# A Pool queue in which each turn's gather is issued ahead of its scatter, in a decoder layer with a routed expert stage

## The chip, the core and the metric

The kernel runs on one core of one Trainium2 chip. The metric is the device time of one execution in microseconds, the median of several runs. TensorE (PE) multiplies, VectorE (DVE) and ScalarE (ACT) work element by element, GpSimd (Pool) here issues the indirect DMAs, and SyncE (SP) issues the plain ones.

## What is computed

One decoder layer on 1024 tokens of width 256, in float32: layer norm and self-attention with 32 query and 8 key heads, layer norm and a small cross-attention, then layer norm and a mixture of experts, each with a residual. The change lies in the last of them. Cut to what matters, the reference is:

```python
scores = sigmoid(xf @ gate_w.T)                    # 1024 tokens, 16 experts
idx = top_k(masked(scores + expert_bias), 4)       # four experts for each token, out of two groups of four
w = take(scores, idx); w = w / sum(w)
h = silu(xf @ w1[e]) * (xf @ w3[e])                # 256 -> 176, for each expert e
y = sum over the four experts of w * (h @ w2[e])   # 176 -> 256
z = (silu(xf @ sw1) * (xf @ sw3)) @ sw2            # shared expert, for every token
return x + y + z
```

## The kernel before, in words

Attention and cross-attention take the first 290 us or so; the change doesn't touch them. In the routed expert stage the 4096 (token, expert) pairs are sorted by expert and cut into `NB` = 47 blocks of 128 rows. Each block belongs to one expert. Here G(n) is the gather that brings the 128 rows of block n from the table `tab` (`token_rows` in the trace) into a place in SBUF, and S(b) is the scatter that writes the 128 result rows of block b to their places in `rows` (`expert_rows` in the trace). Both are indirect DMAs that Pool issues, one after the other, from one program: `rows_in` (L941) and `rows_out` (L947).

Gathers have 15 places: `first_rows` holds `ahead` = 6 blocks, once each, and a ring of `ring` = 9 further places (`rows_in`, `f_xn`, `xq`, `wx` in the trace) is used again and again. G(0) to G(14) are issued first, in one go. The 32 others, G(15) to G(46), are spread over the turns of a loop over b = 0 to 46: turns 2 to 5, 7 to 10, 12 to 15 and so on up to 37 to 40 have a gather each, every fifth turn has none. Before such a gather Pool waits until TensorE has transposed block n - 9, whose place it takes (`b_xT`). Before S(b) Pool waits until ACT has copied the result rows of block b to SBUF (`b_y`).

A block goes through the engines so. TensorE, in step i of its loop: `up(i)` (the rows of block i times w1 and w3), `gated_T(i-1)` (a transposition), `down(i-2)` (times w2), `rows_T(i+2)` (L1835: waits until G(i+2) has landed, then transposes its rows). All of it is in this order, so a late gather holds TensorE at `rows_T`. ACT, in the same step: `silu(i)`, `h_high(i-1)`, `rows_ready(i-2)` (L1139, the copy to `rows_out`, called y(b) below), `x_high(i+2)` (L1123). The copy y(b) writes one of three buffers, so it waits until S(b-3) has landed (`b_out`). DVE: `gated(i)`, `h_low(i-1)`, `x_low(i+2)`, and in the first twelve steps `weight_low` (L1320), which splits the weights of a later expert, in four instructions of 304 columns.

At the end SP loads the result rows back as four tensors of 1 MB, `ranked_rows` (L880): load r waits until S(0) to S(43 + r) have landed, and DVE adds them, weighted, to the output (L1533), which SP stores.

Of the kernel before, what the change touches and what calls it, by code (L numbers as in the profile page):

```python
# [74 lines left out]
def bc(ap, axis, n):  # L75

    a = ap.unsqueeze(axis)
    shape = list(a.shape)
    shape[axis] = n
    return a.broadcast_to(shape)  # L80
# [130 lines left out]
def norm_power(nc, pool, tiles, n, mhalf, tmp, s_var, s_pow):  # L211

    part = slice(tiles.start, tiles.stop)
    pool.wait_ge(s_var, n + 1)
    nc.gpsimd.tensor_tensor(tmp[:, 1, part], tmp[:, 0, part], mhalf[:, 0:len(tiles)], ALU.pow).then_inc(s_pow, 1)
# [320 lines left out]
def attention_phase(nc, com, X, QR, KR, V, ident, staged, kept, s_first, s_qk, s_vb, s_wo, mask, ident_b, d, tab, rows,  # L536
# [11 lines left out]
    with ExitStack() as ctx:  # L548
        k = Kit(nc, ctx)

        Q, _, v_mem, KB, VB = staged
        xnT, wv = kept
        Q = [x[:].rearrange("p (a n) -> p a n", a=2) for x in Q]
# [41 lines left out]
        def rows_at(b):  # L595
            return first_rows[:, b, :] if b < ahead else row_slots[(b - ahead) % ring]
# [176 lines left out]
        def landing(b):  # L773
            if b < ahead:
                return b_in[b // 2], 2
            return b_in[ahead // 2 + (b - ahead) % ring], (b - ahead) // ring + 1
# [11 lines left out]
        def cross_exps(i, n):  # L788
            return XE_last if is_last(i, n) else XE
# [4 lines left out]
        def cross(i, r, distance):  # L794


            n, rest = divmod(r - distance, 4)
            if rest or (isinstance(i, int) and not 0 <= 2 * i + n < NT):
                return None
            return n  # L800
# [4 lines left out]
        def tile(t):  # L805
            return divmod(t, 2)
# [80 lines left out]
        @block.gpsimd  # L887
        def _(pool):
            def probs(i, q):
                pool.wait_ge(s_inv, 8 * i + q + 1)  # L890
                e = EX[:, q % 4, :, :].rearrange("p x (g s) -> p (x g) s", g=2)
                nc.gpsimd.tensor_tensor(e, e, bc(ri[:, q % 4, :], 2, SEQ), ALU.mult).then_inc(s_norm, 1)  # L892

            def cross_probs(i, n):
                pool.wait_ge(x_inv, 2 * i + n + 1)
                xe = cross_exps(i, n)
                nc.gpsimd.tensor_tensor(xe, xe, bc(xri[:], 2, SEQ), ALU.mult).then_inc(x_prob, 1)

            def cross_power(i, n):
                pool.wait_ge(x_var, 2 * i + n + 1)  # L900
                nc.gpsimd.tensor_tensor(rs[:, 1:2], rs[:, 0:1], com.mhalf[:, 0:1], ALU.pow).then_inc(x_pow, 1)

            def power(g):
                norm_power(nc, pool, com.groups[g], g, com.mhalf, com.tmp, com.s_var, com.s_pow)

            def step(i, r):
                if isinstance(i, int) and 8 * i + r == X_KV - 2:
                    nc.gpsimd.memset(kbx, 0.0).then_inc(x_zero, 1)
                    nc.gpsimd.memset(vbx, 0.0).then_inc(x_zero, 1)
                q = r - 1  # L910
                if steps.live(i, q):
                    probs(i, q)
                n = cross(i, r, X_SUM)
                if n is not None:
                    cross_probs(i, n)
                n = cross(i, r, X_VAR)
                if n is not None:
                    cross_power(i, n)

            nc.gpsimd.memset(v_mem[1][:], 0.0).then_inc(s_vzero, 1)  # L920
            steps.run(pool, step)
            power(0)
            cross_power(*tile(NT - 2))
            cross_probs(*tile(NT - 3))
            cross_power(*tile(NT - 1))
            cross_probs(*tile(NT - 2))
            cross_probs(*tile(NT - 1))
            nc.gpsimd.memset(sel[:, NT, :], 0.0)
            nc.gpsimd.memset(ones[:], 1.0)
            pool.wait_ge(s_res, NT)  # L930
            for c in cum:
                nc.gpsimd.memset(c[:, :, 0:8], 0.0)
            nc.gpsimd.memset(hs[:, :, SH:NSC * P], 0.0)
            nc.gpsimd.memset(hb[:, :, INTER:2 * P], 0.0).then_inc(s_zero, 1)
            power(1)
            power(2)

            def rows_in(b):
                if b >= ahead + ring:
                    pool.wait_ge(b_xT, b - ring + 1)  # L940
                nc.gpsimd.indirect_dma_start(  # L941
                    out=rows_at(b), out_offset=None, in_=tab,
                    in_offset=bass.IndirectOffsetOnAxis(ap=src_i[:, 1, b:b + 1], axis=0)).then_inc(landing(b)[0], 16)

            def rows_out(b):
                pool.wait_ge(b_y, b + 1)
                nc.gpsimd.indirect_dma_start(  # L947
                    out=rows, out_offset=bass.IndirectOffsetOnAxis(ap=dst_i[:, b:b + 1], axis=0),
                    in_=yb[:, b % 3, :], in_offset=None, bounds_check=TOPK * T - 1, oob_is_err=False
                ).then_inc(b_out[b % 3], 16)  # L950

            pool.wait_ge(com.s_tab, 48)
            pool.wait_ge(s_src, 1)
            for b in range(ahead + ring):
                rows_in(b)
            pool.wait_ge(s_dst, 1)
            coming = iter(range(ahead + ring, NB))
            for b in range(NB):
                rows_out(b)
                if b >= 2 and (b - 2) % 5 < 4:  # L960
                    for n in itertools.islice(coming, 1):
                        rows_in(n)
            assert next(coming, None) is None

        @block.scalar
# [571 lines left out]
        def _(pe):  # L1537
# [157 lines left out]
            def normed_T(g):  # L1695
                tiles = com.groups[g]
                pe.wait_ge(f_xn, tiles.stop)
                for kc, (dst, _) in enumerate(transposed(g)):
                    for q in range(len(tiles)):
                        last = nc.tensor.transpose(dst[:, q * P:(q + 1) * P], xns[g][:, q, kc * P:(kc + 1) * P],  # L1700
                                                   ident[:])
                last.then_inc(f_tr, 1)
# [300 lines left out]
```

## Time and profile before

| | us |
|---|---|
| median of 3 runs (463.68 to 467.1) | 465.29 |
| the profiled execution, its own time | 465.37 |
| its span (first to last instruction) | 463.6 |
| first scatter to last scatter issued by Pool | 326.66 to 442.54 |
| last gather issued by Pool | 429.84 |
| last DVE addition ends | about 461 |

Times in the views are microseconds from the start of the span. A row of a timeline gives start, duration, engine, line, operation, output<-input, and in brackets how long its engine had been idle and what ended that. For an indirect DMA of Pool the duration is the time in which Pool issues it; the transfer ends later, and the landing times are counted from the start of the issue.

### The profile page before, as it was taken

How to read it: one execution, taken by the hardware profiler on the slowest of the kernel's cores; microseconds unless marked ns; L12 is line 12 of the kernel's file. 1: busy time of each engine (PE TensorE's matmuls, PEld its weight loads, DVE VectorE, ACT ScalarE, POOL GpSimd, SP SyncE). 2: the span in 40 equal slices, each digit the busy share in tenths (PEclk: the TensorE clock that was granted, in tenths of full speed). 3: DMA queues.
4: the chain of work that ended last, by engine and by line, in shares of the span. 5: the costliest groups of instructions: out<-in, count | busy, mean ns of one | idle time of the engine just before them, and what ended most of it. 6: DMA issues, size and time to landing. Idle time of an engine off the chain costs nothing.

```text
span 463.6 us, 8413 instructions
## 1 busy us (share of the span) xinstructions
PE 392.8 (85%) x2500; PEld 344.9 (74%) x2515; DVE 347.3 (75%) x772; ACT 196.6 (42%) x468; POOL 212.8 (46%) x204
## 2 busy tenths in 40 slices
PE   1999999789999999999985677897998999987800
PEld 1788887679989898898873457895887899876700
DVE  6899995977788879898777789867986654433337
ACT  2111133444555554564654343245864555543400
POOL 4299995324223233231322100057687777776420
PEclk9999999999999999999999788799999999999965
DMA  4332313655535244110134160019612333223176
GB/s 147 136 138 69 87 31 86 144 138 135 114 75 116 66 98 110 45 29 0 43 107 204 65 243 1 0 57 372 220 60 99 94 104 84 74 65 75 37 227 226
DMA packets 39715, 48.92 MB, mean 106 GB/s; under 512 B 22172, under 2 KB 30751, under 8 KB 39424
## 3 DMA queue, kind: packets, MB, share of 16 engines
q1 hardware_dynamic: 35168, 38.10, 28.2%
q0 software_dynamic: 4512, 10.37, 7.4%
q8 instruction: 19, 0.31, 0.3%
q14 instruction: 16, 0.13, 0.1%
HBM read 29.57 MB, written 8.26 MB: 82 GB/s over the span
## 4 chain that ended last, share of the span: by engine, by line
PE 37%; DVE 22%; issue 9%; POOL 7%; DMA 6%; ACT 2%; DVEq 0%; SPq 0%; POOLq 0%; ACTq 0%
PE ps_scores L1555 5%; PE ps_outT L1577 4%; POOL expert_rows L947 3%; PE ps_y L128 2%; PE ps_y L129 2%; PE ps_y L130 2%; PE ps_scores L128 2%; DMA ranked_rows<-expert_rows 2%; PE ps_probsT L1565 2%; DMA expert_rows<-rows_out,row_target 2%; PE ps_x_out L1610 2%; DVE probabilities L1197 1%; DVE row_max L1193 1%; PE ps_scores L130 1%; PE ps_scores L129 1%
## 5 line engine op out<-in xcount | busy, mean ns | idle before, releaser
L892 POOL TENSOR_TENSOR probabilities<-probabilities,row_inv 128x512 f32<-128x512 f32 x32 | 34.1, 1066 | 102.7 <-DVE row_inv L1205 102.7
L947 POOL DMA_INDIRECT expert_rows<-rows_out,row_target x47 | 49.8, 1059 | 23.1 <-issue 11.9
L969 ACT ACTIVATE probabilities<-probabilities 128x512 f32<-128x512 f32 x32 | 20.2, 632 | 62.2 <-DVE probabilities L1197 62.2
L128 PE MATMUL ps_y<-wo_hi,out_T_hi 128*128 128x256 f32 x128 | 40.2, 314 | 0.0
L129 PE MATMUL ps_y<-wo_lo,out_T_hi 128*128 128x256 f32 x128 | 36.1, 282 | 0.0
L130 PE MATMUL ps_y<-wo_hi,out_T_lo 128*128 128x256 f32 x128 | 36.0, 282 | 0.0
L1577 PE MATMUL ps_outT<-probs_T,v_blocks 128*128 128x256 f32 x128 | 33.8, 386 | 1.8 <-DVE out_T_lo L1174 1.8
L1555 PE MATMUL ps_scores<-k_blocks,q_tile 128*128 128x128 f32 x256 | 33.7, 275 | 1.5 <-DMA q_tile<-q_rotated 0.6
L1555 PEld LDWEIGHTS ps_scores<-k_blocks,q_tile 128*128 128x128 f32 x256 | 33.9, 193 | 1.4
L1174 DVE TENSOR_TENSOR out_T_lo<-ps_outT,out_T_hi 128x512 fp32r<-128x512 f32 x32 | 22.0, 688 | 14.7 <-ACT out_T_hi L982 14.6
L1193 DVE TENSOR_REDUCE row_max<-ps_scores 128x8 f32<-128x512 f32 x32 | 21.9, 685 | 7.6 <-PE ps_scores L1555 7.4
L128 PEld LDWEIGHTS ps_y<-wo_hi,out_T_hi 128*128 128x128 f32 x128 | 24.3, 190 | 2.7 <-issue 2.3
L941 POOL DMA_INDIRECT first_rows<-token_rows,row_source x6 | 6.4, 1064 | 42.6 <-DVE row_source L1467 41.1
L1577 PEld LDWEIGHTS ps_outT<-probs_T,v_blocks 128*128 128x128 f32 x128 | 21.8, 190 | 5.0 <-issue 2.9
L1320 DVE TENSOR_TENSOR experts<-expert_raw,experts 128x304 fp32r<-128x304 f32 (+1 forms) x52 | 25.1, 539 | 0.0
L129 PEld LDWEIGHTS ps_y<-wo_lo,out_T_hi 128*128 128x128 f32 x128 | 24.3, 190 | 0.4
L476 DVE TENSOR_TENSOR q_tile<-ps_transposed,cos_sin 128x1024 f32<-128x1024 f32 x20 | 23.6, 1215 | 1.4 <-PE ps_transposed L130 1.4
L130 PEld LDWEIGHTS ps_y<-wo_hi,out_T_lo 128*128 128x128 f32 x128 | 24.3, 190 | 0.0
L1197 DVE TENSOR_TENSOR probabilities<-ps_scores,row_max 128x512 f32<-128x512 f32 x32 | 22.1, 691 | 1.1
L1565 PE MATMUL ps_probsT<-ident,probabilities 128*128 128x128 f32 x128 | 19.5, 275 | 3.0 <-POOL probabilities L892 2.8
L128 PE MATMUL ps_scores<-experts,rows_T_hi 128*128 x48 | 17.8, 372 | 4.6 <-issue 4.0
L1202 DVE TENSOR_REDUCE row_sum<-probabilities 128x8 f32<-128x512 f32 x32 | 21.6, 675 | 0.0
(335 smaller groups left out, 1291.5 us busy)
## 6 DMA issues: line engine op xcount, KB each, us to landing
expert_raw<-in_experts SPq DMA_DIRECT2D x16, 608.0 KB, 7.2
q_tile<-q_rotated SPq DMA_DIRECT2D x64, 128.0 KB, 2.3
ranked_rows<-expert_rows SPq DMA_DIRECT2D x4, 1024.0 KB, 6.9
w_raw<-in_wqk SPq DMA_DIRECT2D x10, 256.0 KB, 2.8
wo_raw<-in_wo SPq DMA_DIRECT2D x2, 1024.0 KB, 5.2
k_blocks<-k_rotated SPq DMA_DIRECT2D x64, 32.0 KB, 1.9
v_blocks<-v SPq DMA_DIRECT2D x32, 64.0 KB, 2.2
x<-in_x SPq DMA_DIRECT2D x4, 256.0 KB, 3.5
```

The costliest lines, as they stand in the source:

```text
L128: pe.matmul(out, w[0][w_sl], x[0][x_sl], start=first, stop=False)
L129: pe.matmul(out, w[0][w_sl], x[1][x_sl], start=False, stop=False)
L130: return pe.matmul(out, w[1][w_sl], x[0][x_sl], start=False, stop=last)
L476: last = nc.vector.tensor_tensor(pr[a].rearrange("p m (b s) -> p m b s", s=SEQ), bc(ps[:, a, :].rearrange("p (b s) -> p b s", s=SEQ), 1, 2 ...
L892: nc.gpsimd.tensor_tensor(e, e, bc(ri[:, q % 4, :], 2, SEQ), ALU.mult).then_inc(s_norm, 1)
L947: nc.gpsimd.indirect_dma_start(out=rows, out_offset=bass.IndirectOffsetOnAxis(ap=dst_i[:, b:b + 1], axis=0), in_=yb[:, b % 3, :], in_offse ...
L1193: nc.vector.tensor_reduce(mx[:, r % 2, :], part, AX.X, ALU.max).then_inc(s_max, 1)
L1197: nc.vector.tensor_tensor(EX[:, r % 4, :, :].rearrange("p x (g s) -> p (x g) s", g=2), part, bc(mx[:, r % 2, :], 2, SEQ), ALU.subtract).th ...
L1320: last = nc.vector.tensor_tensor(com.W[:, lo], com.raw[e][:, j * n:(j + 1) * n], as_f32(com.W[:, hi]), ALU.subtract)
L1555: last = nc.tensor.matmul(ps_s[r % 2][:, x * P:(x + 1) * P], Q[ring][:, gh, m0:m0 + P], KB[ring][:, gh, s, b, :], start=False, stop=x == 3)
L1565: last = nc.tensor.transpose(ps_p[:, x * P:(x + 1) * P], EX[:, q % 4, x, :], ident[:])
L1577: last = nc.tensor.matmul(ps_o[:, x * 2 * P:(x + 1) * 2 * P], VB[ring][:, b, 2 * x + gh, :], PT[:, q % 2, x, :], start=True, stop=True)
```

## The change

In a turn that has a gather, the gather is now issued ahead of the scatter of the same turn. Which turns have one, which block it brings, the place that it fills and what each of the two waits for are as before.

```diff
             for b in range(NB):
-                rows_out(b)
                 if b >= 2 and (b - 2) % 5 < 4:
                     for n in itertools.islice(coming, 1):
                         rows_in(n)
+                rows_out(b)
             assert next(coming, None) is None
```

Pool's queue where the first gathers of the loop stand, before (G(13) and G(14), S(0), then S(1) and S(2), then G(15)):

```order
L941 DMA wx<-token_rows,row_source 128x256 x2
L947 DMA expert_rows<-rows_out,row_target 4096x256 [waits b_rows_ready,e_targets]
L947 DMA expert_rows<-rows_out,row_target 4096x256 [waits b_rows_ready] x2
L941 DMA rows_in<-token_rows,row_source 128x256 [waits b_rows_transposed]
L947 DMA expert_rows<-rows_out,row_target 4096x256 [waits b_rows_ready]
```

The whole difference between the two queues, on Pool and on no other engine:

```order
@@ -108,5 +108,5 @@
 L941 DMA wx<-token_rows,row_source 128x256 x2
 L947 DMA expert_rows<-rows_out,row_target 4096x256 [waits b_rows_ready,e_targets]
-L947 DMA expert_rows<-rows_out,row_target 4096x256 [waits b_rows_ready] x2
+L947 DMA expert_rows<-rows_out,row_target 4096x256 [waits b_rows_ready]
 L941 DMA rows_in<-token_rows,row_source 128x256 [waits b_rows_transposed]
 L947 DMA expert_rows<-rows_out,row_target 4096x256 [waits b_rows_ready]
@@ -172,4 +172,4 @@
 L947 DMA expert_rows<-rows_out,row_target 4096x256 [waits b_rows_ready]
 L941 DMA f_xn<-token_rows,row_source 128x256 [waits b_rows_transposed]
-L947 DMA expert_rows<-rows_out,row_target 4096x256 [waits b_rows_ready] x6
+L947 DMA expert_rows<-rows_out,row_target 4096x256 [waits b_rows_ready] x7
 L548 UNCONDITIONAL_BRANCH
```

G(15) now stands ahead of S(2), and S(40) behind G(46), the last gather. Between them scatters and gathers alternate as before, each gather one instruction further ahead.

## Rows read from the trace of the kernel before

**Rows 1.** The page: the span, and the busy time of the engines.
```profile
span 463.6 us, 8413 instructions
PE 392.8 (85%) x2500; PEld 344.9 (74%) x2515; DVE 347.3 (75%) x772; ACT 196.6 (42%) x468; POOL 212.8 (46%) x204
```

**Rows 2.** The chain of waits, in time: start, us, what ran or landed.
```profile
384.19 0.99 POOL expert_rows L947
...
408.94 2.77 DMA xq<-token_rows,row_source
...
420.65 3.65 DMA rows_in<-token_rows,row_source
...
429.84 3.87 DMA f_xn<-token_rows,row_source
...
446.30 8.23 DMA ranked_rows<-expert_rows
```

**Rows 3.** Timeline of Pool, 331 to 349 us.
```profile
331.59 0.98 POOL L947 DMA_INDIRECT expert_rows<-rows_out,row_target  x1 [1.43 <-ACT rows_out L1139]
332.88 1.46 POOL L941 DMA_INDIRECT rows_in<-token_rows,row_source  x1 [0.30 <-issue]
334.65 2.16 POOL L947 DMA_INDIRECT expert_rows<-rows_out,row_target  x1 [0.31 <-issue]
...
344.45 1.14 POOL L947 DMA_INDIRECT expert_rows<-rows_out,row_target  x1 [0.30 <-issue]
...
348.50 1.01 POOL L947 DMA_INDIRECT expert_rows<-rows_out,row_target  x1 [0.30 <-issue]
```

**Rows 4.** Timeline of Pool, 403 to 438 us.
```profile
403.72 1.01 POOL L947 DMA_INDIRECT expert_rows<-rows_out,row_target  x1 [0.30 <-issue]
...
419.36 0.99 POOL L947 DMA_INDIRECT expert_rows<-rows_out,row_target  x1 [0.30 <-issue]
420.65 0.99 POOL L941 DMA_INDIRECT rows_in<-token_rows,row_source  x1 [0.30 <-issue]
421.95 1.01 POOL L947 DMA_INDIRECT expert_rows<-rows_out,row_target  x1 [0.30 <-issue]
...
425.95 0.99 POOL L941 DMA_INDIRECT f_xn<-token_rows,row_source  x1 [0.30 <-issue]
428.53 1.01 POOL L947 DMA_INDIRECT expert_rows<-rows_out,row_target  x1 [1.60 <-ACT rows_out L1139]
429.84 0.99 POOL L941 DMA_INDIRECT f_xn<-token_rows,row_source  x1 [0.30 <-issue]
...
437.93 0.98 POOL L947 DMA_INDIRECT expert_rows<-rows_out,row_target  x1 [3.14 <-ACT rows_out L1139]
```

**Rows 5.** Timeline of TensorE: `rows_T` of blocks 6, 43, 45 and 46.
```profile
330.25 0.38 PE L1835 MATMUL ps_y<-ident,rows_in 128*128 128x128 f32 x2
...
424.35 0.44 PE L1835 MATMUL ps_outT<-ident,rows_in 128*128 128x128 f32 x2 [0.89 <-DMA rows_in<-token_rows,row_source]
...
429.79 0.38 PE L1835 MATMUL ps_outT<-ident,f_xn 128*128 128x128 f32 x2
...
433.75 0.44 PE L1835 MATMUL ps_y<-ident,f_xn 128*128 128x128 f32 x2 [1.13 <-DMA f_xn<-token_rows,row_source]
```

**Rows 6.** Timeline of ACT: y(17), y(18), y(20), y(34), y(40).
```profile
369.30 0.37 ACT L1139 COPY rows_out<-ps_x_out 128x256 f32<-128x256 f32 x1 [0.34 <-PE ps_x_out L130]
...
371.44 0.37 ACT L1139 COPY rows_out<-ps_scores 128x256 f32<-128x256 f32 x1 [0.34 <-PE ps_scores L130]
...
375.87 0.37 ACT L1139 COPY rows_out<-ps_scores 128x256 f32<-128x256 f32 x1 [0.34 <-PE ps_scores L130]
...
408.88 0.37 ACT L1139 COPY rows_out<-ps_scores 128x256 f32<-128x256 f32 x1 [0.48 <-DMA expert_rows<-rows_out,row_target]
...
427.39 0.37 ACT L1139 COPY rows_out<-ps_scores 128x256 f32<-128x256 f32 x1 [0.34 <-PE ps_scores L130]
```

**Rows 7.** Waits, 326 to 464 us: us in total, times, longest.
```profile
ACT rows_out L1139 <- DMA expert_rows<-rows_out,row_target: 14.9, 15, 2.3
```

**Rows 8.** Scatters issued between 375 and 408 us: time to landing.
```profile
DMA to landing us min/median/max: 2.1/2.4/2.7
```

**Rows 9.** Timeline of DVE: `weight_low` in one step.
```profile
334.31 1.62 DVE L1320 TENSOR_TENSOR experts<-expert_raw,experts 128x304 fp32r<-128x304 f32 x4
```

## The prediction, made before the change was run

> **What bounds the kernel now.** I began with the page [rows 1]. TensorE is busy for 85% of the span and Pool for 46%, averages over stages of quite different kinds, so they settle nothing here. The chain of waits, read in order of time, does [rows 2]. From 375 to 410 us it runs through Pool's indirect DMAs one after another; from 408.94 on its long pieces are the landings of single gathers (2.77, 3.65, 3.87 us), and behind the last scatters come the loads of the ranked rows. So the change sits on the path that sets the end.
>
> Pool's timeline shows why. From 332.88 to about 424 us Pool starts an instruction 0.30 us after the one before ends [rows 3, 4]: it never waits for data. One instruction of about 1.00 us with 0.30 us in front is a **slot** of 1.30 us (419.36, 420.65, 421.95). Five turns hold nine instructions, 9 x 1.30 = 11.7 us, or 2.34 us for a block. TensorE could go faster: y(17) and y(18), without a wait for DMA, start 2.14 us apart. From y(20) to y(34), 14 blocks take 33.01 us, 2.36 us each [rows 6]. That is Pool's pace, so Pool is the server that everyone queues for.
>
> There are two ways to feel it. ACT's copy y(b) waits for S(b-3) to land, 15 times and 14.9 us in all [rows 7]. And TensorE waits for gathers. A gather comes only in four turns of five, on average every 2.93 us, while blocks are used up every 2.34 us, so the lead of the 15 early gathers melts. From about 403 us on each `rows_T` starts as its gather lands. The last ones: G(43) is issued at 420.65 and used at 424.35, 3.70 us later; G(46) at 429.84 and 433.75, 3.91 us later [rows 4, 5].
>
> **The change, part by part.** It adds and removes nothing; the 79 indirect DMAs of the loop stay. In every turn with a gather, two neighbours swap their slots: the gather comes one slot earlier, the scatter one slot later.
>
> *The start of the train.* S(2) began at 331.59 after a wait of 1.43 us for y(2), G(15) at 332.88 [rows 3]. G(15) needs only `rows_T(6)`, 330.25 + 0.38 = 330.63 [rows 5]; allowing the 0.7 us between an ACT copy's end and its scatter's start (y(40): 427.39 + 0.37 = 427.76, S(40): 428.53, 0.77), it can start at about 331.4, and S(2) at 332.7 in place of G(15)'s 332.88. That is 0.2 us early at best. I count it as nothing, since the next instructions are stretched to 2.16 us beside DVE's `weight_low`, whose steps they follow (below).
>
> *The scatters.* 32 of the 47 come one slot, 1.30 us, later. Behind them stands y(b+3), and behind that, on ACT, `x_high(b+5)` and so `up(b+5)`. While Pool is saturated this costs nothing at the end as long as Pool itself doesn't run dry: S(b-3) lands 2.4 us after it starts [rows 8], y(b) takes 0.37, the start of S(b) another 0.77, in sum 3.6 us, and from S(b-3) to S(b) five or six slots pass, 6.5 to 7.8 us. The cover is 2.9 us. It also has to be shown that TensorE reaches the gather-bound stretch in time. Block n is transposed in the step after `up(n-2)`, whose rows stand behind y(n-6) on ACT, which waits for S(n-9). For n = 39 that is S(30), issued at 403.72, now at 405.02. Add 2.4 for the landing, about 1.1 for `x_high` and `x_low` (0.38 + 0.42, and hand-overs) and 2.1 for a step of TensorE: 410.6. G(39), issued at 408.94, now 407.64, lands 2.77 us later, 410.4. The two are level at block 39; from there on the gathers are the later ones (for G(46) the scatter path allows it more than 4 us before its landing). So the later scatters are hidden at the end, if barely at block 39.
>
> *The gathers.* In the gather-bound stretch one slot earlier is 1.30 us earlier. G(43) takes the slot of S(37), 419.36, and lands at 419.36 + 3.70 = 423.06 instead of 424.35 [rows 4, 5]. There is a second gain at the very end. Pool stood still for 1.60 us ahead of S(40), which waited for y(40) at 427.39, and G(46) stood behind S(40) [rows 4, 6]. Now the order is G(43) S(37) G(44) S(38) G(45) S(39) G(46) S(40), and nothing in front of G(46) waits: eight slots from 419.36, G(46) is the seventh, 419.36 + 6 x 1.30 = 427.16, 2.68 us ahead of 429.84. It lands at 427.16 + 3.9 = 431.1. TensorE gets there as early: two steps from 424.35 to 429.79 take 5.44 us, a further one of about 2.7, so 423.06 + 5.44 + 2.7 = 431.2, against 433.75. The gain is 2.55 us; what is late next is TensorE's own steps and the landing together.
>
> *The tail.* Behind `rows_T(46)` TensorE, ACT and Pool do what they did: S(43), at 437.93 after an idle time of 3.14 us [rows 4], moves to about 435.4, the ranked loads behind it likewise, and the last one's 8.23 us [rows 2] stays as it is.
>
> *Pool beside DVE*, the cost that the trace doesn't settle. Between 332.88 and 344.15 us five Pool instructions took 1.46 to 2.16 us instead of 1.00, of both kinds, and S(5) took 1.14 [rows 3]. Four `weight_low` instructions in a row take 1.62 us in each step of 2.45 us [rows 9], and S(3), started 0.34 us into them, ended 0.88 us after they did (334.31 + 1.62 = 335.93; 334.65 + 2.16 = 336.81). But S(7), in the same position at 348.50, took 1.01. An instruction caught this way costs up to 1.16 us, and it falls in step with DVE, one for each step. The order of the two kinds doesn't change the slots, so I take the same sum; the bounds are the stretch gone (about 5.4 us less) and one that catches the seven instructions behind it too (7 x 1.16 = 8.1 us more). Swapped scatters make y(7) some 2.4 us later, which moves the last three runs of `weight_low`, so the sum can well change.
>
> Here a rule speaks on price. The Trainium skill, page "SBUF — State Buffer", section "SBUF: two separate sides", says that DVE, in an instruction with two SBUF inputs, and a GpSimd instruction that reads SBUF exclude each other, and that the loser waits for the end of that one instruction. One `weight_low` instruction is about 0.4 us (1.62 / 4), so by the rule a catch would cost at most that, and seven of them 2.8 us, not 8.1. The trace agrees that Pool resumes when DVE ends, but its instructions waited through up to four DVE instructions.
>
> The sum: 465.37 (the profiled execution, 463.6 of span and 1.8 around it; 0.08 over the median of 465.29) - 2.55 = **462.8 us**.
>
> **The rivals.**
> (A) The slots move late: one or two more Pool instructions are caught by `weight_low` as it shifts. For it: S(6) and S(7) would fall in runs that now come later. Against it: S(5) and S(7) escaped. 462.8 + 1.2 to 2.3 = 464.0 to 465.1.
> (B) The slots move early: G(15), ahead by a fraction of a microsecond, lets one instruction slip in before a `weight_low` run, and Pool gains a DVE step of 2.45 us over the whole saturated stretch. 462.8 - 2.45 = 460.4; twice, 457.9. For it: the stretch is in lockstep, so a small shift decides a whole step.
> (C) Slower: `weight_low` runs, held back by the later y(7) and y(8), stay in lockstep with Pool beyond 344.45, where before they lost it. It decides from the third caught instruction on, 3 x 1.16 = 3.5 > 2.55: 466.3, and with all seven 470.9. Against it: DVE's work there is the same three runs.
> (D) The gathers aren't what TensorE waits for: then only the order changes, and the time stays, 465.4. The landings of 3.70 and 3.91 us [rows 4, 5] speak against it; a gather's landing would have to lengthen by its slot.
>
> **How the numbers follow.** Forecast 0.50, A 0.20, B 0.17, C 0.08, D 0.05. The range, 459.8 to 466.5, takes in the forecast, A, D, the single step of B and the mildest C, and about 1 us for the spread of a median. One per cent, 4.65 us, is what a measurement of this kernel can tell from no change; it is reached below 460.6 (B: 0.15) and above 469.9 (C at its worst: 0.04). The rest, 0.81, lies within.
>
> **What would show it.** In the changed profile G(46) is issued 2 to 3 us earlier than 429.84, with no idle time in front of it, and `rows_T(46)` near 431.2; slots of 1.30 us still run from 333 to 424; the waits of y for scatters grow beyond 14.9 us without moving the end. I am wrong if Pool idles between 350 and 420 us, if `rows_T(43)` no longer starts at its gather's landing, or if the stretched instructions at 333 to 345 us are more or fewer than five.

## The result

| | us |
|---|---|
| before, median of 4 runs (463.01 to 467.10) | 464.49 |
| the change, median of 4 runs (458.10 to 460.26) | 459.96 |
| ratio, with its 95% interval | 0.989 (0.986 to 0.992) |
| forecast | 462.8, a gain of 2.55 |

The ratio is a gain of 5.1 us (3.6 to 6.6), where the two medians alone differ by 4.5. The time lies at the lower edge of the range, but the gain is twice the forecast one, and 2.55 lies outside the interval. A second set of the change, six runs against 24 of before, gives 459.93 and 0.9894 (0.9874 to 0.9914), or 4.9 us.

The page of the changed kernel, and two of its waits from 320 us on (engine, line, what it waited for: us in total, times, longest):

```profile
span 456.3 us, 8428 instructions
```
```profile
ACT rows_out L1139 <- DMA expert_rows<-rows_out,row_target: 19.7, 20, 2.3
POOL expert_rows L947 <- ACT rows_out L1139: 4.5, 3, 1.7
```

ACT waits longer for scatters than before [rows 7], 20 times instead of 15, as the later scatters should make it. Pool waits less for ACT. The same row before:

```profile
POOL expert_rows L947 <- ACT rows_out L1139: 11.3, 9, 3.1
```

The end of the changed kernel, Pool's timeline (G(43), G(46), S(40), S(43)):

```profile
415.02 0.99 POOL L941 DMA_INDIRECT rows_in<-token_rows,row_source  x1 [0.30 <-issue]
...
422.84 0.99 POOL L941 DMA_INDIRECT f_xn<-token_rows,row_source  x1 [0.30 <-issue]
424.14 1.01 POOL L947 DMA_INDIRECT expert_rows<-rows_out,row_target  x1 [0.30 <-issue]
...
430.81 0.98 POOL L947 DMA_INDIRECT expert_rows<-rows_out,row_target  x1 [1.61 <-ACT rows_out L1139]
```

The idle 1.60 us in front of S(40) is gone, and the 3.14 us in front of S(43) are 1.61 [rows 4]. G(46) comes 7.00 us earlier than 429.84. Part of that is no effect of the swap: the first gather of the stage was issued at 305.34 before and at 303.78 here, and over all profiles of this study it lies between 303.1 and 305.7, whatever the order. It goes with TensorE's granted clock just ahead of it (285 to 303 us): 0.81 before, 0.91 here. Of all profiles, the three with 0.81 have that gather latest, at 305.3 to 305.7, and the others, with 0.88 to 0.91, at 303.1 to 305.1. So below every time of the stage is counted from the first gather's issue:

| us from the first gather to | S(6) | G(46) | S(46) |
|---|---|---|---|
| before | 41.85 | 124.50 | 137.20 |
| the change, first profile | 39.18 | 119.06 | 131.70 |
| the change, second profile | 40.80 | 120.44 | 132.96 |

At S(6), where I had expected no difference, the change is already 2.67 us ahead in one profile and 1.05 in the other. The start of Pool's saturated stretch in the first of them:

```profile
323.38 2.05 POOL L941 DMA_INDIRECT wx<-token_rows,row_source  x1 [0.30 <-issue]
325.74 2.22 POOL L947 DMA_INDIRECT expert_rows<-rows_out,row_target  x1 [0.30 <-issue]
328.27 2.13 POOL L947 DMA_INDIRECT expert_rows<-rows_out,row_target  x1 [0.30 <-issue]
330.70 2.13 POOL L941 DMA_INDIRECT rows_in<-token_rows,row_source  x1 [0.30 <-issue]
333.14 1.00 POOL L947 DMA_INDIRECT expert_rows<-rows_out,row_target  x1 [0.30 <-issue]
```

The stretched instructions are not where they were [rows 3], and those of 2 us and more are four. They begin with G(14), which takes 1.27 us in the profile of before, and end with G(15); the stretch fills time in which Pool otherwise waited for y(1) and y(2).

### The profile page after: what moved, and what is told of

The parts are those of the page before. It is cut to its first block, busy times and chain, and to the rows that moved or that the text cites. A ratio compares the mean times of both kernels' runs of the same rounds, so it can differ in the third digit from the quotient of the medians.

```text
span 456.3 us, 8428 instructions
## 1 busy us (share of the span) xinstructions
PE 388.1 (85%) x2515; PEld 340.3 (75%) x2515; DVE 346.5 (76%) x772; ACT 195.6 (43%) x468; POOL 212.4 (47%) x204
## 4 chain that ended last, share of the span: by engine, by line
PE 46%; DVE 22%; issue 5%; DMA 4%; POOL 3%; ACT 1%; DVEq 0%; SPq 0%; POOLq 0%; ACTq 0%
PE ps_outT L1577 5%; PE ps_scores L1555 5%; PE ps_scores L128 3%; PE ps_scores L129 2%; PE ps_scores L130 2%; PE ps_y L128 2%; PE ps_y L129 2%; PE ps_x_scores L128 2%; PE ps_y L130 2%; DMA ranked_rows<-expert_rows 2%; PE ps_probsT L1565 2%; DVE probabilities L1197 2%; DVE row_max L1193 1%; PE ps_x_scores L129 1%; PE ps_x_scores L130 1%
## 5 line engine op out<-in xcount | busy, mean ns | idle before, releaser
L1506 DVE TENSOR_TENSOR rows_T_lo<-ps_y,rows_T_hi 128x256 fp32r<-128x256 f32 x24 | 10.1, 421 | 14.5 <-ACT rows_T_hi L1123 13.3
```

## The experiments

Two theories stood against each other. **Slots**: the gain comes from the gather-bound end alone, and my sum of it was too small. **Start**: the swap also changes how Pool falls in with DVE's `weight_low` runs near 330 to 345 us. A third was that the start is luck of each run. The ratios compare each kernel with before on the same chip.

**The swap in part of the turns.** The diff is against the changed kernel. Where the condition holds, the gather goes first; elsewhere the order is that of before. The condition was `b >= 32` (tail_only, shown), `b < 7` (head_only), `7 <= b < 32` (mid_only) and `b == 40` (turn40_only).

```diff
+                if not (b >= 32):
+                    rows_out(b)
                 if b >= 2 and (b - 2) % 5 < 4:
                     ...
-                rows_out(b)
+                if b >= 32:
+                    rows_out(b)
```

> The gather goes first only in turns 32 to 40 (G(39) to G(46)); turns 2 to 30 are as before. Theory 'slots': only the gather-bound end counts, so nearly the whole forecast gain is here, 2.3 to 2.7 us below before, with the stretched Pool instructions near 333 to 344 us as before. Theory 'everything follows from the start of the train': no more than 1 us below before.

> The gather goes first only in turns 2 to 5 (G(15) to G(18)). Theory 'slots': 0 +- 0.5 us against before, since no gather of the end moves. Theory 'the swap shifts the phase of Pool against the DVE runs': one DVE step, about 2.45 us, below before, with S(6) issued about 2.5 us earlier after the first gather than before. Theory 'the phase is luck from run to run': no mean difference, but runs spread over more than 2 us.

> The gather goes first only in turns 7 to 30 (G(19) to G(38)). All theories that put the gain at the end or at the start: within 0.5 us of before. Theory 'later scatters cost': 0.5 to 2 us slower, ACT's waits for scatters well above before's 14.9 us.

> Only in turn 40 the gather (G(46)) goes ahead of the scatter (S(40)); the rest is as before. Theory 'idle time in front of the last gather': G(46) comes 2.6 us earlier, rows_T(46) is held by TensorE's own steps and gains 1.15 us plus about 0.3 us of restart, so 1.1 to 1.5 us below before. Rival 'only the slots of the saturated stretch count': 0 +- 0.4 us.

> The change itself again, with a second profile. If its stretched Pool instructions stand in the same places as in the first profile of the change (from G(14) to G(15)) and its time is 4.5 to 5.5 us below before, the early gain of about 2.5 us belongs to the change; if they stand as in before, and the time is about 2.6 us below before, the first profile was luck.

| | median us | ratio to before (95%) | gain, us | S(6) | S(46) |
|---|---|---|---|---|---|
| tail_only | 462.40 | 0.9952 (0.9933 to 0.9971) | 2.2 | 41.88 | 134.03 |
| head_only | 463.19 | 0.9978 (0.9958 to 0.9998) | 1.0 | 40.73 | 135.77 |
| mid_only | 464.14 | 0.9985 (0.9966 to 1.0004) | 0.7 | 41.86 | 136.98 |
| turn40_only | 462.46 | 0.9954 (0.9929 to 0.9979) | 2.1 | 41.87 | 135.22 |
| the change again | 459.93 | 0.9894 (0.9874 to 0.9914) | 4.9 | 40.80 | 132.96 |

(The gain is the ratio's distance from 1 times 465 us; the last two columns are from the first gather, in the profile.) From the first gather to S(46), before takes 137.20. The tail alone is 3.17 less, the head alone 1.43 less (of which 1.12 stand at S(6)), the middle 0.22 less. The second profile of the change is 4.24 less: the tail's 3.17 and the 1.05 at S(6). In run times the three parts make 3.9 us, against 4.9 for the whole; their intervals allow that. The interval of the middle includes no gain at all.

S(6) speaks on the third theory, by which the start would be luck. The four profiles with turns 2 to 5 in the order of before (before, tail_only, mid_only, turn40_only) have it at 41.85 to 41.88, the three with those turns swapped (head_only, the second of the change, and no_hole36 below) at 40.73 to 40.80. So the order sets the start, by 1.1 us. Only the first profile of the change stands apart, at 39.18, and what is more there may be luck. Neither case expected of the second profile came as a whole: the gain is the large one, but the stretched instructions stand neither as in the first profile nor as in before.

*The tail.* Turn 40 by itself gives 1.98 us from the first gather. I had expected 1.1 to 1.5. TensorE's timeline there, `rows_T(46)` and the first instruction of `up(45)`:

```profile
430.84 0.39 PE L1838 MATMUL ps_y<-ident,f_xn 128*128 128x128 f32 x2
431.00 0.42 PE L128 MATMUL ps_x_scores<-experts,rows_T_hi 128*128 x1
```

and the second of these in the kernel before:

```profile
434.60 0.42 PE L128 MATMUL ps_x_scores<-experts,rows_T_hi 128*128 x1 [0.41 <-issue]
```

Before, `rows_T(46)` stood waiting for its gather, began at 433.75 [rows 5], and the next instruction began 0.85 us later. Here it didn't have to wait, and 0.16 us passed, 0.69 less. `rows_T(46)` itself is 1.35 us earlier (430.84 - 303.78 = 127.06, against 433.75 - 305.34 = 128.41), near the 1.15 us that I had expected; 1.35 + 0.69 = 2.04 is the measured 1.98.

But 0.69 us isn't a fixed price. In the last steps of the profiles the next instruction came 0.84 or 0.85 us after every `rows_T` that had waited for a landing, and anything from 0.13 to 0.82 us after one that had not. For block 46 the gap is 0.51 us in tail_only, 0.46 in the second profile of the change, and 0.60 in the first:

```profile
426.87 0.39 PE L1835 MATMUL ps_y<-ident,f_xn 128*128 128x128 f32 x2
427.47 0.42 PE L128 MATMUL ps_x_scores<-experts,rows_T_hi 128*128 x1 [0.21 <-issue]
```

So the 3.17 us of tail_only are made up otherwise. From the first gather, `rows_T(43)` comes at 117.43 instead of 119.01, 1.58 us earlier where the forecast had 1.30; `rows_T(46)` at 125.60 instead of 128.41, 2.81 earlier where it had 2.55; the gap behind it is 0.34 shorter (0.51 against 0.85), in sum 3.15. G(43) is issued 1.54 us earlier (113.77 against 115.31), 0.24 more than a slot. What gave the 0.24 isn't shown; the same G(43), not swapped, also comes 0.53 us earlier in mid_only (114.78), so such amounts come and go without a slot. Turn 40 alone gives 1.98 of the 3.17 us, the swaps in turns 32 to 39 the rest.

*The head.* In the second profile of the change, Pool (G(15) to S(6), of which S(5) is left out):

```profile
330.11 1.00 POOL L941 DMA_INDIRECT rows_in<-token_rows,row_source  x1 [0.78 <-ACT rows_out L1139]
331.41 2.15 POOL L947 DMA_INDIRECT expert_rows<-rows_out,row_target  x1 [0.30 <-issue]
333.87 2.14 POOL L941 DMA_INDIRECT rows_in<-token_rows,row_source  x1 [0.30 <-issue]
336.31 2.16 POOL L947 DMA_INDIRECT expert_rows<-rows_out,row_target  x1 [0.30 <-issue]
338.77 2.13 POOL L941 DMA_INDIRECT rows_in<-token_rows,row_source  x1 [0.30 <-issue]
341.21 1.13 POOL L947 DMA_INDIRECT expert_rows<-rows_out,row_target  x1 [0.30 <-issue]
342.65 0.99 POOL L941 DMA_INDIRECT f_xn<-token_rows,row_source  x1 [0.30 <-PE ps_outT L1835]
...
345.25 1.01 POOL L947 DMA_INDIRECT expert_rows<-rows_out,row_target  x1 [0.30 <-issue]
```

DVE's `weight_low` runs beside them, and ACT's y(6):

```profile
335.97 1.61 DVE L1320 TENSOR_TENSOR experts<-expert_raw,experts 128x304 fp32r<-128x304 f32 x4
...
338.43 1.61 DVE L1320 TENSOR_TENSOR experts<-expert_raw,experts 128x304 fp32r<-128x304 f32 x4
...
341.00 1.62 DVE L1320 TENSOR_TENSOR experts<-expert_raw,experts 128x304 fp32r<-128x304 f32 x4
```
```profile
339.98 0.37 ACT L1139 COPY rows_out<-ps_scores 128x256 f32<-128x256 f32 x1 [0.47 <-DMA expert_rows<-rows_out,row_target]
```

Each stretched instruction starts 0.34 or 0.35 us into a run and ends 0.86 to 0.89 us after it (336.31 and 338.47, the run 335.97 to 337.58). Pool's next one starts 0.30 us later, which is 0.34 us into the next run: both have a period of 2.45 us, and while it lasts the lockstep keeps itself up. In these profiles it ended where DVE's period slipped. At 341.00 the run is 2.57 us behind the one before, because y(6) waited 0.47 us for S(3), and `x_high` and `x_low` stand behind y(6). S(4) now starts 0.21 us into the run and takes 1.13. In before the runs still came at 2.45 there, and the first slip was one step later, when y(7) waited for S(4):

```profile
339.21 1.62 DVE L1320 TENSOR_TENSOR experts<-expert_raw,experts 128x304 fp32r<-128x304 f32 x4
...
341.66 1.62 DVE L1320 TENSOR_TENSOR experts<-expert_raw,experts 128x304 fp32r<-128x304 f32 x4
...
344.25 1.62 DVE L1320 TENSOR_TENSOR experts<-expert_raw,experts 128x304 fp32r<-128x304 f32 x4
```

So the swap makes S(3) late enough to hold ACT one step sooner, that breaks the lockstep one step sooner, and the catches end one place sooner in the queue: S(4) is free where before G(17) was caught, about 1.1 us. A longer wait of ACT saves Pool time. The lead of G(15) itself is lost: it starts 25.66 us after the first gather, where S(2) started at 26.25, but then S(2) is caught for 2.15 us where G(15) before took 1.46, and the next instruction starts at 29.42 against 29.31. head_only shows the same slip (runs at 337.76 and 340.34, 2.58 us apart, with y(6) held 0.48 us) and the same four full catches, with S(6) at 40.73.

The first profile of the change is one where the lockstep began earlier, at G(14), and y(3) slipped already at 332.17. It was the fastest run of its set, 458.10; the others took 459.73 to 460.26. It also had the highest granted clock of the set (0.970, against 0.957 to 0.963), so its speed can't be put down to the start alone. Why G(14) was caught there and in no other profile with runs of four short instructions is open: in before too it started 0.39 us into a run. The place in the run doesn't settle it elsewhere either. In the same profile S(3), once the lockstep was broken, started 0.33 us into a run (335.65) and was free:

```profile
335.98 1.01 POOL L947 DMA_INDIRECT expert_rows<-rows_out,row_target  x1 [0.30 <-issue]
```

Over the eight profiles with runs of four short instructions, Pool instructions that started 0.33 to 0.37 us into a run were held for 2.13 to 2.16 us in some cases and took 0.99 to 1.01 in others. So it is shown that the catches end with the slip (1.12 to 1.14 us at 0.20 to 0.22 us into the run, in all seven profiles where a train of catches ended so), and not shown what lets a catch begin.

**`weight_low` with one SBUF operand.** For the twelve experts from `DVE_FIRST` = 4 on, the low part is raw times 1.0 instead of raw minus high part. Both kernels leave the real low parts out, so their output isn't the layer's. one_before has Pool's order of before, one_after the new one.

```diff
-                    last = nc.vector.tensor_tensor(com.W[:, lo], com.raw[e][:, j * n:(j + 1) * n],
-                                                   as_f32(com.W[:, hi]), ALU.subtract)
+                    if e < DVE_FIRST:
+                        ...
+                    else:
+                        last = nc.vector.tensor_scalar(com.W[:, lo], com.raw[e][:, j * n:(j + 1) * n],
+                                                       1.0, None, ALU.mult)
```

> Order of before; the twelve weight_low runs of the routed stage read one SBUF operand instead of two (raw times 1.0 instead of raw minus high part), so the weights' low parts are not the real ones. Theory 'DVE's two operands hold Pool': no Pool instruction beside them takes 2.1 us, S(6) comes some 3 to 5 us earlier, and the time falls by 2.5 to 5 us against before. Rival 'the stretch has another cause': five stretched instructions as before, time within 1 us.

> Order of the change with the same weight_low of one SBUF operand (the weights' low parts are not the real ones). With the stretch gone in both, the difference to one_before is the slots alone: 2.6 us below it by the forecast's sum. Rival 'the order itself gains 5 us': 5 us below one_before.

one_before took 458.23 us, ratio 0.9867 (0.9842 to 0.9891), one_after 454.75, ratio 0.9799 (0.9776 to 0.9822). Pool's timeline in one_before, G(15), S(3) and S(4), where before has 1.46, 2.16 and 2.16 us:

```profile
331.79 0.99 POOL L941 DMA_INDIRECT rows_in<-token_rows,row_source  x1 [0.30 <-PE ps_outT L1839]
333.08 1.00 POOL L947 DMA_INDIRECT expert_rows<-rows_out,row_target  x1 [0.30 <-issue]
...
335.69 1.00 POOL L947 DMA_INDIRECT expert_rows<-rows_out,row_target  x1 [0.30 <-issue]
```

S(6) stands at 35.94, 5.9 us earlier, and the run time falls by 6.2 us, both more than the 3 to 5 and 2.5 to 5 expected. The instructions of DVE are also shorter (335 ns on average against 467), so not all of it need be the hold. With the stretch gone in both orders the swap gives 3.5 us by the medians, 3.2 by the ratios, more than the 2.6 expected. In the profiles S(6) comes at 35.14 in one_after, 0.80 us sooner than in one_before, and S(46) at 127.40 instead of 131.26. So 3.06 of the 3.86 us arise behind S(6), about what the tail gives alone, and 0.80 at the start, with no catch to lose: there G(15) fills Pool's wait for y(2), and its lead stays.

**`weight_low` spread over the step, and in one piece.** The last argument, new in `weight_low`, names which of the four quarters are done. Cut to the loop:

```diff
             for i in range(NB + 1):
+                late = DVE_FIRST + i < E
                 if i < NB:
                     gated(i)
+                if late:
+                    weight_low(DVE_FIRST + i, 4, (0,))
                 if i >= 1:
                     h_low(i - 1)
+                if late:
+                    weight_low(DVE_FIRST + i, 4, (1,))
                 if i + 2 < NB:
                     x_low(i + 2)
-                if DVE_FIRST + i < E:
-                    weight_low(DVE_FIRST + i, 4)
+                if late:
+                    weight_low(DVE_FIRST + i, 4, (2, 3))
```

whole_after, in the order of the change, has `weight_low(DVE_FIRST + i, 1)` in place of `weight_low(DVE_FIRST + i, 4)`.

> Order of Pool as before; the four weight_low instructions of a step stand apart (one behind gated, one behind h_low, two behind x_low). Theory 'a run of instructions with two SBUF operands holds Pool to its end': no Pool instruction over 1.5 us, S(6) 3 to 5 us earlier after the first gather, time 3 to 5 us below before. Rival 'the operands matter, not that they stand together': stretched as before, within 1 us.

> The change with weight_low spread as in spread_before. Theory: the two gains add, about 3.3 us (as one_after below one_before) below spread_before, 455 to 457.5 us. Rival 'they are the same gain': the time of the change, 460 us.

> The change with weight_low as one instruction of 1216 columns instead of four of 304. Theory 'a held Pool instruction waits for the end of DVE's run': the run lasts 1.41 instead of 1.62 us, so the stretched instructions take about 1.9 instead of 2.15 us, and the time falls by 0 to 1.5 us against the change. If the lock were given up between single instructions, one long one would hold Pool more than four short ones: 1 to 3 us slower than the change.

spread_before: 460.81 us, 0.9913 (0.9887 to 0.9939), S(6) at 38.13, S(46) at 134.06. spread_after: 458.01 us, 0.9864 (0.9838 to 0.9891), S(6) at 38.01, S(46) at 130.85. The longest Pool instruction of spread_after beside the spread `weight_low` is:

```profile
330.60 1.52 POOL L947 DMA_INDIRECT expert_rows<-rows_out,row_target  x1 [0.30 <-issue]
```

With two operands still read, Pool was no longer held for four instructions: that took their standing together. By the ratios spread_before gains 4.0 us on before. The head's part of the swap all but disappears (38.01 against 38.13); at S(46) it gives 134.06 - 130.85 = 3.21, as 3.17 in tail_only. In run times the swap gives less here, 2.8 us by the medians and 2.3 by the ratios, where 3.3 was expected, and 458.0 missed the expected 455 to 457.5.

whole_after: 461.77 us, 0.9943 (0.9922 to 0.9964), 1.8 us slower than the change by the medians. DVE and Pool there:

```profile
336.25 1.41 DVE L1320 TENSOR_TENSOR experts<-expert_raw,experts 128x1216 fp32r<-128x1216 f32 x1
```
```profile
335.05 1.25 POOL L947 DMA_INDIRECT expert_rows<-rows_out,row_target  x1 [0.30 <-issue]
336.61 1.93 POOL L941 DMA_INDIRECT rows_in<-token_rows,row_source  x1 [0.31 <-issue]
```

Each catch is shorter, 1.93 us, and again ends 0.88 us after DVE, as the first theory had it, but the time went the other way. It fell in the range of the second, 1 to 3 us slower, without its mechanism, since no catch is longer. Nine instructions took 1.89 to 2.04 us, from G(12) to G(20), against four in the change, and neither theory had their number. Where they fall matters too: at S(6) whole_after stands at 40.88, level with the change's 40.80, so the catches up to there cost nothing more. S(46) is at 134.86 against 132.96; S(7) and G(20), caught for 1.90 and 1.92 us behind S(6), make up most of that.

**A gather in turn 36 too**, so that G(43) to G(46) come one slot earlier.

```diff
-                if b >= 2 and (b - 2) % 5 < 4:
+                if b in (*range(36, 40),) or 2 <= b < 36 and (b - 2) % 5 < 4:
```

> The change, and turn 36 has a gather too, so G(43) to G(46) come one slot (1.30 us) earlier still. Theory: rows_T(43) waited 0.9 us or so for its gather in the changed kernel, so 0.5 to 1.0 us below the change. Rival 'scatters bind there now' (y(35) waited 2.25 us for one): no gain, or up to 0.7 us slower than the change.

> The change, weight_low spread as in spread_after, and turn 36 has a gather too (G(43) to G(46) one slot earlier). Theory 'the gather of block 43 still holds the end' (rows_T(43) waits 0.8 us for it): 0.5 to 1.0 us below spread_after's 458.0. Rival 'scatters and TensorE's steps hold it', as no_hole36 against the change suggests: within 0.4 us of 458.0.

no_hole36: 459.46 us, 0.9892 (0.9864 to 0.9919), which can't be told from the change. From the first gather, S(46) comes at 131.75 instead of 132.96, but that stage began at 305.65 in this profile, the latest of all. spread_no_hole: 456.97 us, 0.9829 (0.9800 to 0.9858), S(46) at 129.77 instead of 130.85. The intervals of spread_after and spread_no_hole overlap, so a gain of 1 us from turn 36 is not shown, though the profiles point to it. It is the fastest kernel that computes the whole layer: 7.3 us below before, 3 us below the change.

## Why the prediction was right or wrong, point by point

- *The bound.* Right: Pool's slots of 1.30 us, then single gathers. The ends of tail_only and turn40_only move as that reading says. One sentence went too far, that each `rows_T` from 403 us on starts as its gather lands: `rows_T(45)` has no wait in front [rows 5]. The sum didn't use it.
- *The gathers.* Right in kind, too small: this term was 2.55 us, and the whole tail is worth 3.17. The step that failed is the sentence on what is late next, which counted TensorE's step and the landing and took the rest as unchanged. `rows_T(46)` is 2.81 us earlier in tail_only instead of 2.55, and the gap behind it shrinks by 0.34, since it no longer stalls.
- *The scatters.* Right: ACT waits 4.8 us more in all (19.7 against 14.9), and mid_only, which moves twenty scatters and no late gather, isn't slower (0.9985, 0.9966 to 1.0004).
- *The start of the train.* This step failed too. I counted it as nothing and wrote that the order of the two kinds doesn't change the slots. The lead of G(15) was 0.59 us, not 0.2, though it didn't outlast the first catch. I had seen that y(7) would come later and shift `weight_low`, and looked in it for a loss only (rival C); the shift is what ends the lockstep. head_only measures the term: 1.0 us by run times (0.1 to 2.0), 1.1 at S(6). The bound for the stretch gone was a little off as well: the five stretched instructions and S(5) come to about 5.2 us, not 5.4.
- *Rival B* had the sign and the place, and its 460.4 lies near the measured 460. Its mechanism (an instruction that slips in before a run) and its size (a full step of 2.45 us) fit one profile of two at best: 2.67 us at S(6) in the first, 1.05 in the second. It had a chance of 0.17.
- *The rule on SBUF.* The Trainium skill ("SBUF — State Buffer", section "SBUF: two separate sides") names two SBUF inputs on DVE as a condition of the lock against GpSimd. By that rule, the trace agrees: with one input (one_before) no Pool instruction beside the twelve changed `weight_low` took more than 1.13 us there. It also limits the wait to one DVE instruction. There the measurements differ and decide: behind four of 0.47 us Pool waited to the end of all four (2.13 to 2.16 us instead of 1.00), and spreading them brought the longest to 1.52.
- *The signs.* G(46) was to come 2 to 3 us earlier: from the first gather it is 2.91 in tail_only, but 4.06 and 5.44 in the two profiles of the change. Pool ran on without idling from 350 to 420 us, and `rows_T(43)` still waited for its gather (0.82 us). The sign of being wrong came true: four instructions were stretched to 2 us, not five.
- *The size left over*: tail and head make 4.24 us in the profile, and 4.9 (4.0 to 5.9) is measured in run times. The interval takes in 4.24. That a run sometimes falls in step earlier, as the first profile did, may be the rest; that isn't shown.

## What to carry to other kernels

On a queue that never runs dry, count the places in front of the last transfer that somebody waits for: an exchange of neighbours is worth one place, and more if one of them can stand waiting. Removing a stall can be worth more than its idle time, here 0.34 us more in tail_only and 0.69 in turn40_only, so look also at the gap behind the stalled instruction. Where two engines run in step, don't carry the stretched durations over as a constant: find what keeps the step, and ask what the change does to its period.

## What the runs showed of the hardware

Pool's indirect DMA, 0.95 to 1.03 us to issue, took 2.13 to 2.16 us (once 2.22, at 0.29) when it was caught 0.33 to 0.37 us into a run of four DVE instructions with two SBUF operands, and ended 0.86 to 0.89 us after the run; started 0.20 to 0.22 us into it, it took 1.12 to 1.14. Some that started at 0.33 to 0.37 us took only 0.99 to 1.01; what decides is open. One DVE instruction of 1.41 us did the same as a run: 1.93 us, and 0.88 us after its end. A TensorE transposition that had waited for a landing was followed by its successor after 0.84 or 0.85 us, one that had not after 0.13 to 0.82. The first gather came at 305.3 to 305.7 us in the three profiles with a granted clock of 0.81 from 285 to 303 us, and at 303.1 to 305.1 in the eleven with 0.88 to 0.91.
